# Attention output: one shared accumulation per tile in alternating PSUM banks, and an earlier shift on VectorE

### Which function is being tuned?

```python
# layer 0: linear attention without softmax, a 1x1 convolution, batch norm, plus x
f  = einsum('bni,bim->bnm', theta_x, phi_x) / n
y  = einsum('bnm,bmi->bni', f, g_x)
wy = einsum('ci,bihw->bchw', w_w, y) + w_b
x  = (wy - mean) * rsqrt(var + eps) * gamma + beta + x
# layer 1: softmax attention over max-pooled keys and values
theta = conv1x1(x, theta_w, theta_b)            # (n, 4096, 32)
phi   = maxpool2(conv1x1(x, phi_w, phi_b))      # (n, 32, 1024)
attention = softmax(einsum('nid,ndj->nij', theta, phi), axis=-1)
g     = maxpool2(conv1x1(x, g_w, g_b))          # (n, 128, 1024)
out   = einsum('ncj,nij->nci', g, attention)
out   = gamma * conv1x1(out, out_w, out_b) + x
```

### Which lines change?

`attend` and `convolve` of tile t use bank 6 + t % 2. The product of `y` with `wx`, earlier issued ahead of `attend` (and for tile 0 in step 0), is issued inside `convolve`, in the bank of the attention result, after both halves have been read. The second channel half is made at q = 2 (earlier q = 1) and read out at q = 3 (earlier q = 2). VectorE issues `make_shift` first in its step, ahead of `attn_lo` and `probs_lo`.

```diff
-        B_TP, B_STEP, B_O, B_Y = 4, 4, 6, 7
+        B_TP, B_STEP, B_O = 4, 4, 6
+        def o_bank(t):
+            return psum[:, B_O + t % 2]
...
             def attend(s):
                 pe.wait_ge(pt_lo, s + 1)
                 if q == 0:
-                    if t >= 1:
-                        pe.wait_ge(o_lo, t)
-                    else:
+                    if t >= 2:
+                        pe.wait_ge(y_ev, KT * (t - 1))
+                    elif t == 0:
                         pe.wait_ge(gt_lo, NC)
...
-            def x1_part(t, m):
...
             def convolve(t, m):
-                pe.wait_ge(o_lo, t + 1)
+                if m == 0:
+                    pe.wait_ge(o_lo, t + 1)
+                else:
+                    pe.wait_ge(y_ev, KT * t + m)
...
-                split_product(psum[:, B_Y], woh[:, m * P:(m + 1) * P], wol[:, m * P:(m + 1) * P], oh[:], ol[:],
-                              False, True).then_inc(y_mm, 1)
+                part = slice(m * P, (m + 1) * P)
+                split_product(o_bank(t), wxh[:, part], wxl[:, part], y_t[:, t, 0], y_t[:, t, 1], True, False)
+                split_product(o_bank(t), woh[:, part], wol[:, part], oh[:], ol[:], False, True).then_inc(y_mm, 1)
...
-                if s == 0:
-                    x1_part(0, 0)
-                if q == 0 and 2 <= t < NT:
-                    x1_part(t - 1, 0)
...
-                if q == 1 and 1 <= t < NT:
-                    x1_part(t - 1, 1)
+                if q == 2 and 1 <= t < NT:
                     convolve(t - 1, 1)
...
             for s in range(NS + LAG + 1):
                 t, q = divmod(s - LAG, TL)
+                if shift_of(s) is not None:
+                    make_shift(shift_of(s))
                 if q == 0 and 1 <= t < NT:
                     attn_lo(t - 1)
                 if 1 <= s <= NS:
                     probs_lo(s - 1)
                 if q == 1 and 1 <= t < NT:
                     y_out(t - 1, 0)
-                if q == 2 and 1 <= t < NT:
+                if q == 3 and 1 <= t < NT:
                     y_out(t - 1, 1)
-                if shift_of(s) is not None:
-                    make_shift(shift_of(s))
```

More of the change, by code:

```diff
@@ L261, in o_half @@
         def o_half(h):
-            return psum[:, (B_O, 2)[h], column_half(h)]
+            return psum[:, (B_O + (NT - 1) % 2, 2)[h], column_half(h)]
         def y_half(h, m):
-            return psum[:, ((0, 1), (3, B_Y))[h][m], column_half(h)]
+            return psum[:, ((0, 1), (3, B_STEP))[h][m], column_half(h)]
         def pooled(ap):
@@ L548, in attn_hi @@
                     act.wait_ge(y_mm, KT * t)
-                nc.scalar.copy(oh[:], psum[:, B_O]).then_inc(o_hi, 1)
+                nc.scalar.copy(oh[:], o_bank(t)).then_inc(o_hi, 1)
             def attn_hi_last():
@@ L876, in attend @@
                 for jj in range(2):
-                    ins = split_product(psum[:, B_O], gT[:, 0, 2 * q + jj], gT[:, 1, 2 * q + jj],
+                    ins = split_product(o_bank(t), gT[:, 0, 2 * q + jj], gT[:, 1, 2 * q + jj],
                                         pT[:, s % PRING, 0, jj], pT[:, s % PRING, 1, jj],
@@ L910, in x1_last @@
                 if (h, m) == (1, 1):
-                    pe.wait_ge(y_ev, KT * (NT - 1))
+                    pe.wait_ge(ex2, 2 * NS)
                 part, cols = slice(m * P, (m + 1) * P), column_half(h)
@@ L915, in convolve @@
             def convolve(t, m):
-                pe.wait_ge(o_lo, t + 1)
+                if m == 0:
+                    pe.wait_ge(o_lo, t + 1)
+                else:
+                    pe.wait_ge(y_ev, KT * t + m)
                 if t == 0 and m == 0:
+                    pe.wait_ge(wx_lo, 1)
                     pe.wait_ge(wo_done, 1)
-                split_product(psum[:, B_Y], woh[:, m * P:(m + 1) * P], wol[:, m * P:(m + 1) * P], oh[:], ol[:],
-                              False, True).then_inc(y_mm, 1)
+                part = slice(m * P, (m + 1) * P)
+                split_product(o_bank(t), wxh[:, part], wxl[:, part], y_t[:, t, 0], y_t[:, t, 1], True, False)
+                split_product(o_bank(t), woh[:, part], wol[:, part], oh[:], ol[:], False, True).then_inc(y_mm, 1)
             def convolve_last(h):
@@ L1156, in y_out @@
                     dve.wait_ge(stored[m], 16 * t)
-                stt(ostage[:, m], psum[:, B_Y], smc(S_FB + m), xadd[:, t % 2, m], ALU.add, ALU.add).then_inc(y_ev, 1)
+                stt(ostage[:, m], o_bank(t), smc(S_FB + m), xadd[:, t % 2, m], ALU.add, ALU.add).then_inc(y_ev, 1)
             def y_out_last(h):
@@ L1218, in attn_lo @@
                 dve.wait_ge(o_hi, t + 1)
-                tt(ol[:], psum[:, B_O], oh[:], ALU.subtract).then_inc(o_lo, 1)
+                tt(ol[:], o_bank(t), oh[:], ALU.subtract).then_inc(o_lo, 1)
             def attn_lo_last():
```

### What did one profiled run look like?

How to read it: one execution, slowest core, us unless ns; L and a number is a source line. 1 busy time by engine, 2 the same in 40 slices (tenths; PEclk the granted TensorE clock), 3 DMA queues, 4 the chain that set the end, 5 groups by cost and what they waited for, 6 DMA issues and landing times.

```text
span 193.8 us, 2972 instructions; the slowest of 8 cores (191.6 to 193.8 us)
## 1 busy us (share of the span) xinstructions
PE 174.7 (90%) x1108; PEld 151.2 (78%) x1108; DVE 135.3 (70%) x222; ACT 108.8 (56%) x196; POOL 28.2 (15%) x58
## 2 busy tenths in 40 slices
PE   0779999999999999999999999986979889699993
PEld 0779999999999899999967668662657568478992
DVE  1166577467787698698355996888798898655644
ACT  5244563347546845674353975678878956536310
POOL 1000100000000000000020354000324422524320
PEclk9999999999999999999999999999699999999999
DMA  6899999999999992000000152000000004214133
GB/s 134 262 312 314 329 356 323 316 312 295 284 311 333 317 308 101 3 0 0 0 0 3 41 129 101 0 3 2 3 0 0 0 17 115 87 54 114 49 112 108
DMA packets 11230, 26.87 MB, mean 139 GB/s; under 512 B 1232, under 2 KB 2896, under 8 KB 11216
## 3 DMA queue, kind: packets, MB, share of 16 engines
q1 hardware_dynamic: 11216, 26.68, 43.9%
HBM read 24.32 MB, written 2.10 MB: 136 GB/s over the span
## 4 chain that ended last, share of the span: by engine, by line
PE 71%; DVE 12%; ACT 8%; DMA 4%; issue 3%; SPq 0%; DVEq 0%; ACTq 0%
PE psum L622 10%; PE psum L602 8%; PE psum L604 8%; PE psum L603 8%; PE psum L623 7%; PE psum L624 7%; PE psum L625 4%; DMA in_ring<-in_xT 4%; ACT psum L523 3%; PE psum L861 3%; PE psum L829 3%; PE psum L653 2%; PE psum L658 2%; DVE xT L1059 2%; DVE pT L1215 2%
## 5 line engine op out<-in xcount | busy, mean ns | idle before, releaser
L622 PE MATMUL psum<-xT 128*128 128x258 f32 x128 | 45.4, 355 | 7.8 <-DVE xT L1056 4.9
L1059 DVE TENSOR_TENSOR xT<-in_ring,xT 128x1024 fp32r<-128x1024 f32 x31 | 37.5, 1222 | 17.8 <-ACT xT L443 17.8
L443 ACT CAST xT<-in_ring 128x1024 fp32r<-128x1024 f32 x31 | 32.2, 1054 | 11.6 <-DMA in_ring<-in_xT 11.6
L623 PE MATMUL psum<-xT 128*128 128x258 f32 x128 | 37.7, 295 | 0.0
L624 PE MATMUL psum<-xT 128*128 128x258 f32 x128 | 37.6, 293 | 0.0
L622 PEld LDWEIGHTS psum<-xT 128*128 128x128 f32 x128 | 25.8, 201 | 8.4 <-issue 4.8
L625 PE MATMUL psum<-xT 128*128 128x130 f32 x128 | 29.7, 232 | 0.0
L623 PEld LDWEIGHTS psum<-xT 128*128 128x128 f32 x128 | 26.0, 203 | 0.1
L383 POOL TENSOR_SCALAR pT<-expT 128x1024 fp32r<-128x1024 f32 x16 | 19.0, 1190 | 47.4 <-ACT expT L542 47.4
L624 PEld LDWEIGHTS psum<-xT 128*128 128x128 f32 x128 | 25.7, 201 | 0.0
L625 PEld LDWEIGHTS psum<-xT 128*128 128x128 f32 x128 | 25.6, 200 | 0.0
(11 more groups left out here) (187 smaller groups left out, 322.1 us busy)
## 6 DMA issues: line engine op xcount, KB each, us to landing
in_ring<-in_xT SPq DMA_DIRECT2D x31, 512.0 KB, 11.1
xl<-in_x SPq DMA_DIRECT2D x8, 512.0 KB, 11.6
xadd<-in_x SPq DMA_DIRECT2D x4, 512.0 KB, 5.5
out_y<-ostage SPq DMA_DIRECT2D x6, 256.0 KB, 3.2
in_ring<-in_xT SPq DMA_DIRECT2D x2, 256.0 KB, 2.8
out_y<-ostage SPq DMA_DIRECT2D x4, 128.0 KB, 2.0
wgtT<-in_wgtT SPq DMA_DIRECT2D x1, 256.0 KB, 10.6
theta<-theta SPq DMA_DIRECT2D x4, 64.0 KB, 2.0
```

The lines of the kernel that those rows point to most:

```text
L443: nc.scalar.copy(xT_hi(n), xt_in[:, n % XRING]).then_inc(tr_hi, 1)
L622: nc.tensor.matmul(gram_bank(b, GRAM_C)[:, 0:SYMW], own[:, 0:P], own[:, 0:SYMW], start=first, stop=last)
L623: nc.tensor.matmul(gram_bank(b, GRAM_A)[:, 0:SYMW], low[:, 0:P], own[:, 0:SYMW], start=first, stop=False)
L1059: tt(xT_lo(n), xt_in[:, n % XRING], xT_hi(n), ALU.subtract).then_inc(tr_lo, 1)
```

### How long did it take before?

| | |
|---|---|
| time, median of 3 | 195.86 us |
| profiled execution: its time / span of the slowest core | 195.63 / 193.8 us |
| spans of the 8 cores | 191.6 to 193.8 us |
| busy over the span: TensorE, VectorE, ScalarE, GpSimd | 90%, 70%, 56%, 15% |
| chain that ended last: TensorE, VectorE, ScalarE, DMA | 71%, 12%, 8%, 4% |
| busy in 145 to 150 us: TensorE, VectorE | 5.00 and 4.50 of 5.00 us |
| busy in 175 to 180 us: TensorE, VectorE | 5.00 and 2.95 of 5.00 us |
| TensorE granted clock in 136 to 139 us / from 140 us | 0.50 / 1.00 |
| `probs_lo` (L1215), mean of 16 | 1220 ns |
| store of an output half tile, 256 KB, issue to landing (median of 6) | 3.2 us |

### What was expected?

TensorE was taken to bound the attention stage. Savings of 0.8, 1.1 and 1.6 us at the turns, 3.5 us in all, less 0.3 to 0.9 us at the end, left about 3 us: 192.9 us, range 191.3 to 194.8.

### Did it help?

New time over old: 0.9862, so faster.

The changed kernel takes 193.72 us (median) against 196.18 us for the kernel before, measured beside it: ratio 0.9862, 95% interval 0.9824 to 0.9900. It is faster by 1.4%, inside the range of the prediction, but the gain of 2.5 us is about 0.5 us less than the 3.0 us that were forecast. One of the four executions took 211.4 us, with the cores of one die at a mean granted clock of 0.81 to 0.86, and is left out of the ratio.

The account below looks back on a forecast made before the run.

Parts of the forecast that it names:

- two later turns: TensorE's second and third changes from one tile to the next in the attention stage: forecast savings about 1.1 and 1.6 us.
- Two waits, one after the other: At tile turns TensorE waits for the attention result's low part, then the shift; five waits, 3.9 us, would nearly all go.
- The first turn: Start of the attention stage: about 0.8 us saved, partly because x1 matmuls leave step 0, which ran at half clock.
- strongest way to a loss: Step 0: without x1 matmuls the clock stays at 0.50 another 3 us; with late store 197.0 us; chance of slower 0.04.
- The end: Last output operations: the store, issued about 0.9 us later relative to them, may make the second wait 0.3 to 0.9 us.
- the first term: The 0.8 us saving forecast for the first turn, at the start of the attention stage.

### Why was the prediction right, and which of its terms were not?

**The main cause** of the gain is that VectorE makes the next tile's shift in time that it had idle, ahead of the low parts and of GpSimd's next operation. With this reordering alone and the single bank the kernel took 194.05 us against 196.2 before, 2.2 of the 2.5 us that the whole change gave. The shift is a small tile that VectorE makes once per tile of queries and TensorE transposes; the turns are the stretches in which TensorE goes over from one tile to the next. In each of the two later turns the reordering alone took 0.9 us away (12.34 to 11.45 us, and 5.96 to 5.06 us), which are the 0.80 and 0.79 us that TensorE had waited there for the shift, and 0.1 us more.

**Two waits, one after the other: right, but the two parts are not equal.** The prediction counted the waits for the bank (0.75 and 1.06 us, until VectorE has made the low part of the attention result) and for the shift (0.80 and 0.79 us) together, and said that with both parts made they go. They did: 1.21 us in the first later turn and 1.50 us in the second, where 1.1 and 1.6 were forecast; in the second, TensorE still waits 0.6 us for ScalarE's exponentials, for which 0.2 us had been set down. But the second bank is worth something only with the early shift. Alternating banks with the shift left in its old place took 199.59 us, 3.4 us more than before. There attend ran at once, TensorE then stood up to 2.8 us in one piece before the transposes, the 0.7 us of x1 matmuls (the product of `y` with `wx`) came behind that wait instead of filling the one ahead of attend, and on seven of eight cores the granted clock fell from 2.4 to 1.2 GHz around its end; the two turns took 2.6 us more than before the change. On top of the early shift the banks bring another 0.3 and 0.6 us in the two turns, but the late store (0.64 us) and a longer start of the attention stage (0.55 us on the median core) that come with this part take about as much back, so on the times it is not shown that the second bank gains anything as it stands (193.72 against 194.05 us, intervals of the ratio 0.9824 to 0.9900 and 0.9846 to 0.9926).

**Why the early shift is cheap.** Before the change, in the first of these turns, the first shift operation took 1.00 us at 154.38 and ended at 155.38, where GpSimd's high part of the probabilities, begun at 153.68, ended too (1.70 us):

```profile
153.68 1.70 POOL L383 TENSOR_SCALAR pT<-expT 128x1024 fp32r<-128x1024 f32 x1 [1.75 <-ACT expT L542]
...
154.38 1.00 DVE L1203 TENSOR_TENSOR shift<-nmax,lnden 128x4 f32<-128x4 f32 x1
...
155.70 0.16 DVE L1211 TENSOR_TENSOR shift<-shift,shift_r 128x4 f32<-128x4 f32 x1
```

Issued ahead of the low parts, with GpSimd idle, the same operation takes 0.17 us. The four small operations went from 1.5 us (154.38 to 155.86) to 0.64 us (152.63 to 153.27). The Trainium skill, page "SBUF — State Buffer", section "Who interferes with whom", says that a VectorE instruction with two SBUF inputs contends with a GpSimd instruction that reads SBUF, and that the order of issue decides which of the two is held up. This case's trace agrees, with 1.00 us beside the GpSimd operation and 0.17 us without it. The prediction had counted the order of the operations and not this. The delay of 0.83 us is as long as the waits of 0.80 and 0.79 us: by these rows a shift in its old place, but not held up by GpSimd, would have been ready at about 155.02, before TensorE was through with attend at 155.11 (an estimate). So with the single bank the move may have paid mainly by getting away from GpSimd and not by coming first; no run separates the two.

**The first turn: wrong.** The prediction gave 0.8 us to steps 0 to 2 (from the first `energies2`, with which the attention stage begins, to the transposes of tile 1's shift), from the earlier shift of tile 1 and from three x1 matmuls no longer run there at half clock. Measured, these steps went from 8.70 to 8.93 us. The failed step is that taking matmuls out of a stretch at half clock gives time back: the granted clock stood at 0.50 for 6.8 us on all eight cores, where before it was 3.4 us on five and nothing on three. What the shift is worth there at full clock shows on the cores whose clock did not fall: 8.5 us before, and 7.50 us on the one such core with the shift made first alone. The prediction had the longer stretch as its strongest way to a loss, at 197.0 us, 4.1 us above its forecast; the stretch came, but it cost about 1.2 us (an estimate: the 0.23 us lost, and the 1.0 us that the shift gains at full clock). Three matmuls put back at that place brought the low stretch to 3.4 us on three cores and to 10.2 us on five, and 194.26 us in all, so a mere lack of work at that place is not the whole explanation.

**The end: right.** The prediction had the late store of the last full output half cost 0.3 to 0.9 us. It costs 0.64 us in the last four output operations, of which 0.5 us reach the end of the span: the second of them waits 0.52 us for the store out of the staging tile. Writing the last tile's output over its own residual tile instead, with no such wait, took the four from 2.30 back to 1.66 us, the time from the first of them to the end from 4.87 to 4.36 us (4.34 before the change), and the kernel to 192.64 us.

**The sum.** Forecast: 0.8 + 1.1 + 1.6 - 0.6 = 2.9 us. Measured on median cores: -0.2 + 1.2 + 1.5 - 0.6 = 1.9 us, in the time of the slowest core 2.5 us. The difference between the sums is the first term.

### What carries over to other kernels?

When an engine waits twice in a row, for results that another engine makes in program order, put the small one that it needs last into the idle time ahead of the large ones, before buying buffers: here four operations moved up gave 2.2 us, and the second bank without them cost 3.4 us, 2.6 of them in the turns, since freeing the first wait only moves the idle time to the second and takes the shadow from work that was hidden in the first. Look also at what a small operation runs beside: the first of these four took 1.00 us beside a GpSimd operation and 0.17 us ahead of it. A later step for an output also moves its store; look for what reuses that staging tile at the end. Do not count matmuls removed from a stretch at half clock as time saved before it is seen when the clock comes back.

### What was not expected of the hardware?

The low stretch of TensorE's granted clock at the start of the attention stage was none, 3.4, 6.8 or 10.2 us long on the 48 cores of six kernels. In two kernels with three matmuls at step 0 and the early shift, a fall only some tenths of a microsecond earlier (0.8 to 1.2 us after the first `energies2` instead of 1.4 to 2.1 us) went with 10.2 us instead of 3.4 us, and the time to the transposes of tile 1's shift with 10.2 us instead of 8.0 to 8.6 us. During the long stretches TensorE was busy nearly throughout, 5.62 of 6.00 us and 4.00 of 4.00 us on one such core, and the clock stayed at half all the same.
